# Choosing experts by sorted values, tile by tile, inside the attention steps of an unrolled pipeline

## What was changed

The maximum, the first place and the second place of each token are no longer made by comparisons over the group. VectorE's `max` returns the eight values of a token in falling order, and `max_index` their places; both run for one tile at a time, within step t + 24 of the pipeline. In each group there remain the differences to the best value, the exponential, the weights and the comparison of the two places with the experts' numbers. The first group's work is split over steps 50 and 52. The second rows of the last tile, so far made by GpSimd, are made by VectorE in step 52. All steps are unrolled.

```diff
-ATT = [(-3, TB + 8, False), (TB + 8, NT - 4, True),
-       (NT - 4, NT + 6, False), (NT + 6, NT + TB, True), (NT + TB, NT + TB + 7, False)]
+ATT = [(-3, NT + TB + 7, False)]
...
-                trh2=on(u - 4), logit=on(u - 5))
+                trh2=on(u - 4), logit=on(u - 5), pick=on(u - 6))
...
-                if on["second"]:
+                if on["second"] and s.rep + -LAG - 3 < NT - 1:
...
+            def pick_values(t):
+
+                dve.wait_ge(lgc, t + 1)
+                V.max(ranked[:, t, :], logits[:, t, :]).then_inc(max_d, 1)
+
+            def pick_places(t):
+
+                dve.wait_ge(max_d, t + 1)
+                V.max_index(place_of[:, t, :], ranked[:, t, :], logits[:, t, :]).then_inc(pick_d, 1)
+
+            def choose_pair(lo, hi):
+
+                n = hi - lo
+                dve.wait_ge(pick_d, hi)
+                best = ranked[:, lo:hi, :]
+                TT(over[:, lo:hi, :], best, best[:, :, 0:1].to_broadcast([P, n, E]), ALU.subtract).then_inc(r_act, 1)
+                TT(pair[:, lo:hi, :, :], place_of[:, lo:hi, 0:2].unsqueeze(3).to_broadcast([P, n, 2, E]),
+                   e_id[:, :].unsqueeze(1).unsqueeze(1).to_broadcast([P, n, 2, E]), ALU.is_equal)
+
+            def choose_weights(lo, hi):
+
+                n = hi - lo
+                part = 1 if hi == NT else 0
+                dve.wait_ge(act_pre, 5 + part)
+                second = ex[:, lo:hi, 1]
+                ws = pair_w[:, lo:hi, :]
+                link(RED(total[:, lo:hi], ex[:, lo:hi, :], AX, ALU.add))
+                link(V.scalar_tensor_tensor(den[:, lo:hi], total[:, lo:hi], TOPW_EPS, second, ALU.mult, ALU.add))
+                link(V.tensor_scalar(den[:, lo:hi], den[:, lo:hi], 1.0, None, ALU.add))
+                link(V.reciprocal(ws[:, :, 0], den[:, lo:hi]))
+                link(TT(ws[:, :, 1], ws[:, :, 0], second, ALU.mult))
+                link(TT(pair[:, lo:hi, :, :], pair[:, lo:hi, :, :], ws.unsqueeze(3).to_broadcast([P, n, 2, E]), ALU.mult))
+                TT(wgt[:, lo:hi, :], pair[:, lo:hi, 0, :], pair[:, lo:hi, 1, :], ALU.add).then_inc(r_dve, 1)
+
+            def last_rows(o):
+
+                t = NT - 1
+                dve.wait_ge(norm2, t + 1)
...
+                link(TT(h2[t % 2][:, :], xn2[t % 2][:, :], mod_all[:, B - 1, 2, :], ALU.mult))
+                TT(h2[t % 2][:, :], h2[t % 2][:, :], mod_all[:, B - 1, 1, :], ALU.add).then_inc(h2_last, 1)
...
                     V.tensor_scalar(den_m[:, :, :], o_ps[:, :, P:], DEN_EPS, None, ALU.max).then_inc(dmax, 1)
+                    if on["pick"]:
+                        pick_values(s.t(o - 6))
                     dve.wait_ge(dmax, s.t(o + 1))
                     V.reciprocal(den_r[:, :, :], den_m[:, :, :]).then_inc(drec, 1)
+                    if on["pick"]:
+                        pick_places(s.t(o - 6))
...
                 if s.rep == NT + LAG:
                     dve.wait_ge(plink_s, 13)
-                    choose(0, EARLY)
+                    choose_pair(0, EARLY)
+                if s.rep == NT + LAG + 2:
+                    last_rows(s)
+                    choose_weights(0, EARLY)
+                if on["pick"] and not on["att"]:
+                    pick_values(s.t(-LAG - 6))
+                    pick_places(s.t(-LAG - 6))
...
             steps(dve, step, ATT)
-            choose(EARLY, NT)
+            pick_values(NT - 1)
+            pick_places(NT - 1)
+            choose_pair(EARLY, NT)
+            choose_weights(EARLY, NT)
```

More of the change, by code:

```diff
@@ L18 @@
 F32, F32R = mybir.dt.float32, mybir.dt.float32r
-BF16, I32 = mybir.dt.bfloat16, mybir.dt.int32
+BF16, I32, U32 = mybir.dt.bfloat16, mybir.dt.int32, mybir.dt.uint32
 ALU = mybir.AluOpType
@@ L185, in build_program @@
         logits = sb("logits", [P, NT, E])
-        small = [sb(f"small{i}", [P, NT]) for i in range(8)]
-        rev = sb("rev", [P, E])
+        ranked, place_of = sb("ranked", [P, NT, E]), sb("place_of", [P, NT, E], U32)
+        total, den, pair_w = sb("total", [P, NT]), sb("den", [P, NT]), sb("pair_w", [P, NT, 2])
+        e_id = sb("e_id", [P, E], U32)
         wgt = sb("wgt", [P, NT, E])
@@ L256, in build_program @@
         own.close()
-        big = [sb(f"big{i}", [P, NT, E]) for i in range(8)]
+        over, ex = sb("over", [P, NT, E]), sb("ex", [P, NT, E])
+        pair = sb("pair", [P, NT, 2, E])
         valI, val = sb("valI", [P, 2 * P], I32), sb("val", [P, 2 * P])
@@ L286, in build_program @@
         qT_ps = bank[4][:, D:2 * D]
-        ex = bank[5][:, :]
+        exf = bank[5][:, :]
         oT_ps = [bank[7][:, 0:D], bank[5][:, 0:D]]
@@ L317, in build_program @@
         tr_h2, h2T_d, lg_d, lgc = sem("tr_h2"), sem("h2T_d"), sem("lg_d"), sem("lgc")
+        max_d, pick_d, h2_last = sem("max_d"), sem("pick_d"), sem("h2_last")
         r_dve, r_act, r_pe = sem("r_dve"), sem("r_act"), sem("r_pe")
@@ L373, in step @@
                     o = -LAG - 4
-                    wait(sp, h2_d, s.t(o + 1))
+                    wait(sp, h2_d, min(s.t(o + 1), NT - 1))
+                    if s.t(o) == NT - 1:
+                        sp.wait_ge(h2_last, 1)
                     sp.dma_start(h2_t[s.t(o)], h2[s.par(o)][:, :]).then_inc(st_h2[s.par(o)], 16)
@@ L462, in _ @@
                            allow_small_or_imprecise_dtypes=True).then_inc(plink_s, 1)
-            nc.gpsimd.iota(rev[:, :], pattern=[[-1, E]], base=E, channel_multiplier=0,
+            nc.gpsimd.iota(e_id[:, :], pattern=[[1, E]], base=0, channel_multiplier=0,
                            allow_small_or_imprecise_dtypes=True).then_inc(plink_s, 1)
@@ L584, in exp_logits @@
                 act.wait_ge(r_act, 2 if hi == NT else 1)
-                nc.scalar.activation(big[1][:, lo:hi, :], big[0][:, lo:hi, :], ACT.Exp).then_inc(act_pre, 1)
+                nc.scalar.activation(ex[:, lo:hi, :], over[:, lo:hi, :], ACT.Exp).then_inc(act_pre, 1)
             def copy_v(s):
@@ L634, in step @@
                     wait(act, neg_d, s.t(0))
-                    nc.scalar.activation(ex, neg[:, :], ACT.Exp, scale=-1.0).then_inc(exp_d, 1)
+                    nc.scalar.activation(exf, neg[:, :], ACT.Exp, scale=-1.0).then_inc(exp_d, 1)
                 if on["proj"]:
@@ new lines, in last_rows, with first_stats @@
+            def last_rows(o):
+                t = NT - 1
+                dve.wait_ge(ld_all, 3 * B * 16)
+                dve.wait_ge(norm2, t + 1)
+                dve.wait_ge(st_h2[t % 2], t // 2 * 16)
+                dve.wait_ge(tr_h2, t - 1)
+                link(TT(h2[t % 2][:, :], xn2[t % 2][:, :], mod_all[:, B - 1, 2, :], ALU.mult))
+                TT(h2[t % 2][:, :], h2[t % 2][:, :], mod_all[:, B - 1, 1, :], ALU.add).then_inc(h2_last, 1)
+            def first_stats(s):
+                wait(dve, ld_x[s.par(3)], (s.half(3) + 1) * 16)
+                V.bn_stats(st1[:, :], x_in[s.par(3)][:, :]).then_inc(bn1, 1)
@@ L826, in choose, with variance2, between @@
+            def variance2(s, o):
+                variance(st2, mv2, bn2, ag2, s.t(o + 1))
+                wait(dve, scale2, s.t(o - 1))
+                finish_stats(mv2, nm2[s.par(o)], ve2[s.par(o)], ag2, stat2, s.t(o + 1))
+            def between(s):
+                return stages(s)["qkv"] and stages(s)["scale2"]
+            TT, RED = V.tensor_tensor, V.tensor_reduce
             def choose(lo, hi):
@@ L909, in step @@
                     wait(dve, kv_d, s.t(-1))
-                    V.scalar_tensor_tensor(feat[:, :], rot[s.par(-1)][:, :], 0.0, ex, ALU.max, ALU.add).then_inc(feat_d, 1)
+                    V.scalar_tensor_tensor(feat[:, :], rot[s.par(-1)][:, :], 0.0, exf, ALU.max, ALU.add).then_inc(feat_d, 1)
                 if on["att"]:
@@ L1382, in step @@
                         pe.wait_ge(dve_pre, 6)
-                    wait(pe, h2_d, s.t(o + 1))
+                    wait(pe, h2_d, min(s.t(o + 1), NT - 1))
+                    if s.t(o) == NT - 1:
+                        pe.wait_ge(h2_last, 1)
                     wait(pe, h2T_d, s.t(o))
```

## The computation

```python
h = _layernorm(x) * (1 + ca) + sa
x = x + ga * attention(h)                 # linear attention, elu + 1 features, rotary places
h = _layernorm(x) * (1 + cb) + sb
logits = h @ router_w.T                   # (4096, 8)
probs = softmax(logits)
topw, topi = top_k(probs, 2)
topw = topw / (topw.sum(-1) + 1e-6)
# of each expert the 640 pairs with the largest weight are kept
eo = (silu(disp @ wg) * (disp @ wu)) @ wd
x = x + gb * (weighted sum of each token's kept experts)
```

## Baseline

| | |
|---|---|
| time, median of three runs | 638.24 us |
| time of the profiled execution | 636.71 us |
| its span | 634.9 us |
| TensorE busy | 559.0 us (88%) |
| VectorE busy | 451.7 us (71%) |
| ScalarE busy | 327.9 us (52%) |
| GpSimd busy | 270.6 us (43%) |
| mean granted clock of TensorE | 0.945 |

### Its profile

One profiled execution on the slowest core, in us unless ns is written; L12 is line 12 of the kernel. 1 busy time (PEld: TensorE's weight loads), 2 busy tenths in 40 slices (PEclk: granted clock), 3 DMA queues, 4 the chain that ended last, 5 costly groups with the idle time before them and its releaser, 6 DMA issues.

```text
span 634.9 us, 13174 instructions
## 1 busy us (share of the span) xinstructions
PE 559.0 (88%) x3887; PEld 520.2 (82%) x3887; DVE 451.7 (71%) x1237; ACT 327.9 (52%) x749; POOL 270.6 (43%) x406
## 2 busy tenths in 40 slices
PE   5999899999899322399999999999999999999993
PEld 4677778888677211299999999999999999999993
DVE  4688799897777877877667577677676776666441
ACT  4688778886445334035444545445444454454331
POOL 5788757776778300403035053061080260441321
PEclk9999999999999655589999999999999999999998
DMA  6322469544565730333627336347166165360312
GB/s 173 99 70 81 126 182 278 172 133 153 188 186 180 235 72 1 84 100 85 198 55 157 115 86 146 95 101 185 37 126 197 39 125 162 85 141 4 39 18 26
DMA packets 92474, 75.21 MB, mean 118 GB/s; under 512 B 12156, under 2 KB 89094, under 8 KB 92424
## 3 DMA queue, kind: packets, MB, share of 16 engines
q1 hardware_dynamic: 82344, 57.39, 29.9%
q0 software_dynamic: 8992, 15.90, 13.4%
q10 hardware_dynamic: 1088, 1.31, 0.6%
HBM read 52.41 MB, written 22.16 MB: 117 GB/s over the span
## 4 chain that ended last, share of the span: by engine, by line
PE 61%; DVE 14%; issue 5%; POOL 2%; ACT 2%; DMA 2%; DVEq 0%; POOLq 0%; SPq 0%; ACTq 0%
PE bank L1469 29%; PE bank L1483 14%; PE bank L1504 4%; PE bank L1377 3%; PE bank L1278 2%; DVE hit L969 2%; PE bank L1519 2%; PE bank L1445 1%; DVE x L929 1%; DVE st L931 1%; DMA w_raw<-wd 1%; PE bank L1357 1%; PE bank L1366 1%; PE bank L1426 1%; DMA xg<-h_rows,g_idx 1%
## 5 line engine op out<-in xcount | busy, mean ns | idle before, releaser
L535 POOL DMA_INDIRECT xg<-h_rows,g_idx x40 | 44.2, 1104 | 243.1 <-DVE g_idx L1095 233.3
L1469 PE MATMUL bank<-xT_h,w_h 128*128 128x320 f32 x448 | 140.4, 313 | 1.0 <-DVE xT_l L1124 1.0
L1469 PE MATMUL bank<-xT_l,w_h 128*128 128x320 f32 x448 | 138.8, 310 | 0.0
L1469 PE MATMUL bank<-xT_h,w_l 128*128 128x320 f32 x448 | 138.8, 310 | 0.0
L707 ACT CAST hid_h<-hid 128x320 fp32r<-128x320 f32 x112 | 51.5, 460 | 86.6 <-DVE hid L1152 86.6
L545 POOL DMA_INDIRECT out<-yo,s_idx x40 | 67.3, 1683 | 59.7 <-DVE yo L1217 26.6
L1469 PEld LDWEIGHTS bank<-xT_h,w_h 128*128 128x128 f32 x448 | 85.0, 190 | 1.7 <-issue 1.4
L703 ACT ACTIVATE act_g<-bank 128x320 f32<-128x320 f32 x112 | 49.0, 437 | 71.2 <-PE bank L1469 70.7
L1469 PEld LDWEIGHTS bank<-xT_l,w_h 128*128 128x128 f32 x448 | 85.0, 190 | 0.0
L1469 PEld LDWEIGHTS bank<-xT_h,w_l 128*128 128x128 f32 x448 | 84.9, 189 | 0.0
L1157 DVE TENSOR_TENSOR hid_l<-hid,hid_h 128x320 fp32r<-128x320 f32 x112 | 54.9, 490 | 36.3 <-ACT hid_h L707 36.1
(11 more groups left out here) (223 smaller groups left out, 1286.9 us busy)
## 6 DMA issues: line engine op xcount, KB each, us to landing
w_raw<-wg SPq DMA_DIRECT2D x32, 256.0 KB, 3.3
w_raw<-wu SPq DMA_DIRECT2D x32, 256.0 KB, 4.7
w_raw<-wd SPq DMA_DIRECT2D x16, 512.0 KB, 5.6
x_in<-x SPq DMA_DIRECT2D x32, 128.0 KB, 2.1
q_store<-qT SPq DMA_DIRECT2D x32, 128.0 KB, 2.1
q_in<-q_store SPq DMA_DIRECT2D x32, 128.0 KB, 2.1
x_re<-x SPq DMA_DIRECT2D x32, 128.0 KB, 2.1
out<-x SPq DMA_DIRECT2D x32, 128.0 KB, 1.9
```

The costliest lines, as they stand in the source:

```text
L535: nc.gpsimd.indirect_dma_start(out=xg[par][:, a, :], out_offset=None, in_=h2_rows, in_offset=bass.IndirectOffsetOnAxis(ap=g_idx[par][:, a: ...
L1469: last = MM(bank[2 * h + m][:, 0:HCAP], W[i][:, f, at:at + P], XT[j][:, k, cols], start=n == 0, stop=n == 3 * KC - 1)
```

## Expected

It took VectorE's round from step 38 and the tail as bounds. 638.2 - 2.4 (loops) - 1.2 (tail) + 1.9 (picks) = 636.5 us, leaned to 636.2 us, range 633.0 to 639.4.

## On the chip

New time over old: 0.9964, so close to no change.

| | before | after |
|---|---|---|
| time, median | 638.24 us (17 runs) | 636.19 us (17 runs, 633.56 to 638.62) |
| ratio | | 0.9964, 95% interval 0.995 to 0.9977 |
| time of the profiled execution | 636.71 us | 633.56 us |
| its span | 634.9 us | 631.6 us |

The change makes the kernel faster by 0.36%, between 1.5 and 3.2 us.

The account below looks back on a forecast made before the run.

Parts of the forecast that it names:

- The loops: Hardware loops removed: ten steps save 0.21 us each, 2.1 us; four looped mixed steps perhaps 0.3 us; 2.4 us gained.
- The gap of a looped step to an unrolled one: In the attention-only steps: two steps take 5.43 us inside the loop, 5.01 us outside, so 0.21 us a step.
- The picks: Two operations on 8 values in each step from 24 on: 1.6 us in twelve attention-only steps, 0.3 us in mixed ones.
- a step is a round through VectorE, which is nearly full: From step 38 on, with only second-half attention left, VectorE was claimed to bound each step.
- the estimate of 0.13 us a step: In twelve attention-only steps from 38: first pick hidden in the denominators' latency, second mostly exposed, 1.6 us in all.
- The tail: From last logits' copy to weights: 4.0 us for some seventeen operations becomes 2.8 us for eleven, 1.2 us gained.
- The forecast's lean of 0.3 us for a less crowded tail: In the tail: the first group's pair test leaves it less crowded, so 636.2 us was preferred to 636.5 us.
- the last tile's rows on VectorE give nothing: In the tail: no gain, as the last tile's transpose starts right behind the logits of tile 30.
- The forecast for both picks fully in VectorE's round: Slower case: picks cost 0.45 us in twelve steps, 0.3 us in eight mixed; half the loops' gain returns; 641.9 us.

## Looking back

### Why the prediction came true in its total, and which step of it missed

Put together from the traces, in us. The mixed stretch runs from the sum of step 23 to that of step 28, the attention-only stretch from 37 to 50, the tail from the last sum to the finished weights.

| | mixed | attention only | tail | time, median |
|---|---|---|---|---|
| before | 26.93 | 35.00 | 12.51 | 638.24 and 638.57 |
| only unrolled | 26.65 | 33.59 | 12.51 | 637.08 |
| the change | 26.49 | 33.63 | 11.28 | 636.19 |
| the change again | 26.40 | 33.55 | 11.30 | 635.53 |
| the change, picks doubled | 26.53 | 33.75 | 11.29 | 636.74 |
| the change, last rows on GpSimd | 26.78 | 33.77 | 11.31 | 635.21 |

The stages are of one profiled execution each, the times medians of 5 to 29.

**The main cause.** The kernel gets faster in two places that don't touch each other. The removed hardware loops give 0.2 to 0.5 us in the mixed stretch and 1.2 to 1.5 us in the attention-only one. The new choice of experts gives 1.2 us in the tail. Unrolling alone made the kernel 1.6 us faster (ratio 0.9975, 0.9961 to 0.9988); the whole change, in two series, 2.3 and 3.0 us (ratios 0.9964 and 0.9953). The stages of the change add to 3.0 and 3.2 us in its two traces.

**The loops, forecast 2.4 us: measured 1.7 us where they alone were removed**, and 1.4 to 2.0 us in the four traces that also have the new choice. The gap of a looped step to an unrolled one was read rightly: 5.43 us against 5.01 us for two steps. The chain of waits of the kernel before shows where it sat. In a looped step VectorE had the data and waited for its own queue, at the loop's end (line 101, the `Fori`) and at the waits for values kept in registers (line 87):

```profile
183.29 0.15 issue
183.43 0.06 DVEq L101
183.50 0.05 issue
183.54 0.19 DVE den_m L914
...
184.39 0.05 DVEq L87
...
184.48 0.04 DVEq L87
...
184.57 0.44 DVE x L929
```

The Trainium skill, in "Advanced Engine Details and Errata", section "Control Flow Timing", states about 108 ns for a compare-and-branch and 51 ns for a branch. The rows above have 0.26 us at the loop's end, once in an iteration, and they show too that the branch isn't the whole: the waits against registers add to it. From the sum of step 37 to that of step 49 the changed kernel became 1.95 us shorter, 32.50 to 30.55. But in the last step 0.6 us were given back, 0.4 us of it by a store (the rest is that unrolled steps are long and short in turn): the last sum overwrites a buffer that the store still reads, and this store landed 3.6 us after its issue instead of 1.8 us, while a packet of the instruction queue passed. The four traces with the new choice have it, with 3.6 to 3.8 us to landing and 0.4 to 0.6 us lost over the last two steps (5.36 to 5.61 us instead of 5.00 us). With unrolling alone the same store took 3.3 us and landed just before TensorE was done, so its last two steps took 5.05 us; there another store, issued at 186.19 us with 3.42 us to landing, makes an inner step 2.92 us long, and steps 37 to 49 gained 1.67 us only. The looped kernel had no instruction packet in all its steps 39 to 49. The forecast had no such term.

**The picks, forecast 1.9 us of cost: measured none.** This is the step that missed: "a step is a round through VectorE, which is nearly full". The steps without any pick took 30.83 us from 37 to 49, those with one pair 30.49 and 30.55 us, those with two pairs 30.57 us. VectorE is busy for 20.7 us of the 25.1 us from step 39 to 49, but unrolled it doesn't set the round. (Looped it did: the chain of waits above runs through VectorE's operations and its queue alone.) The chain of waits of the changed kernel, from one sum to the sum of two steps later:

```profile
192.69 0.44 DVE x L998
...
193.15 0.44 DVE st L1000
...
193.73 0.19 DVE mv L805
...
194.02 0.15 DVE nm L810
...
194.31 0.55 POOL rs L507
...
194.94 0.20 POOL sh L509
...
195.28 0.39 issue
195.67 0.36 ACT h2T L661
...
196.07 0.61 PE bank L1444 x4
196.69 0.98 PE bank L1455 x4
...
197.69 0.44 DVE x L998
```

A round of 5.00 us spans two steps and goes through four engines: the statistics of a tile, GpSimd's power, the norm and the copy that ScalarE does in order, the logits and the projection that TensorE does in order. The picks and the attention weights of VectorE are not on it; ahead of the sum at 192.69 us VectorE stood idle for 0.28 us. With unrolling alone, and so without any pick, a round took 5.01 us as well (194.80 to 199.81). That the unrolled steps of the kernel before also took 5.01 us for two was in the forecast, and should have raised the question what sets that number. The trace of before held the answer: its chain of waits already goes through GpSimd, ScalarE and TensorE once the loop ends (from 197.06 us on). So the estimate of 0.13 us a step priced the operations well and put them on the wrong path.

**The tail, forecast 1.2 us: measured 1.20 to 1.23.** The size is right, the account of it only in the main. The forecast took all the 4.0 us from the logits' copy to the weights for a chain of some seventeen small operations, which eleven would replace at 0.21 us each and 0.04 us a link. The rows of VectorE before show nineteen, and they start 0.34 us after the copy's end at 214.04 us, when the first group's work ends:

```profile
214.38 0.20 DVE L838 TENSOR_REDUCE small<-logits 128x6 f32<-128x48 f32 x1
```

So three amounts make up the change's 1.23 us. The chain itself went from 3.65 us (214.38 to 218.03) to 2.57 us (211.84 to 214.41), 1.08 us. The wait for the first group went from 0.34 us to 0.03 us, as that group's work is less and is split over two steps. And 0.16 us were lost ahead of both, as the copy started 8.51 us behind the last sum (203.13 to 211.64) instead of 8.35 us (205.52 to 213.87). With unrolling alone the copy ended at 213.06 us and the chain began at 213.73 us: there the logits came 0.3 us sooner than before, counted from the last sum, and the weights did not, as VectorE was still at the first group. The forecast's lean of 0.3 us for a less crowded tail had no number behind it, but names this wait. That the last tile's rows on VectorE give nothing also held: with these rows on GpSimd the tail was 11.31 us against 11.28 and 11.30 us, as TensorE's transposes of the last tile wait for the logits ahead of them. No run has the split without the new operations, so the share of each in the wait is not known.

**The total.** 636.2 us was forecast and 636.19 us measured, the second series lay at 635.53 us. That the first is met to the hundredth is luck. The picks were priced 1.9 us too dear and the loops 0.4 to 1.0 us too generously; with both put right the terms give 2.6 to 3.2 us where 2.0 us was forecast. The first series, with its 1.5 to 3.2 us, allows either; the second, with 2.2 to 3.9 us, the larger gain alone. The forecast for both picks fully in VectorE's round, 641.9 us, is also added up wrongly: its own terms (5.4 and 2.4 us for the picks, 1.2 us for half the loops' gain, 1.2 us for the tail) give 643.6 us. What is left open is whether the passing instruction packet delays the store; the two stand together in five traces, and no run moved the one without the other.

### What to carry to other kernels

An engine that is busy for 82% of a steady step (VectorE's 20.7 us of the 25.1 us from step 39 to 49) is not thereby the one that sets it: follow the chain of waits from one instance of an instruction to the next, over as many steps as it takes to come back to the same place, before small work is priced. Small independent operations cost nothing here while the round goes through other engines: two more in each step, and four more, left it at 5.00 us. A hardware loop's end and its waits against registers are worth unrolling away where they stand on an engine's path, and the gain is to be checked against what straight code brings with it, here instruction packets beside a store that a step waits for. The tail behind the last tile is counted in links, and from the moment at which the engine is free to start them.

### What the runs showed of the hardware

Sorting 8 values in each of 128 partitions (`MAX8`) took 0.16 us and finding their places 0.15 us behind a load of 0.03 us. In a step each of these three starts 0.02 to 0.17 us behind the operation ahead of it, and the step's length doesn't change. In the tail, where the places wait for the values and nothing lies between, the three take 0.44 us together (211.84 to 212.28).

A store of 128 KB took 1.8 us from issue to landing as a rule in the attention-only steps and 3.56 us where one packet of the instruction queue, 1.4 us of one DMA engine, fell beside it; for about 1.0 us of it the core's whole traffic was 10 to 30 GB/s. The Trainium skill, in "DMA: Bandwidth & Descriptors", section "Queues, rings and completion order", states that an engine takes turns between its queues packet by packet. The trace fits, without naming the engine: the packet ran from 199.8 to 201.2 us, and the 1.0 us of slow traffic began as it ended. Straight code is not free in this sense: there were six instruction packets from the sum of step 39 to that of step 49 after the change and none before.

Stretches with the same instructions differ from kernel to kernel: steps 19 to 23 took 20.06 or 20.07 us in three of the traces and 20.85 to 20.95 us in the other three, and differences of that size between two spans say nothing of a change elsewhere. Steps 28 to 37 took 34.16 to 34.28 us in five traces and 35.57 us in the one with the last rows on GpSimd, where the granted clock of TensorE was at its lower level, 1.2 GHz, from 162 to 165 us; in the others it stayed at the upper one, 2.4 GHz, until the tail.

In the tail the clock fell to the lower level 4.1 us behind the last sum before the change and 3.6 us after it, behind a pause of TensorE of 1.6 us before and 2.1 us after; the logits of tile 29, just behind the pause, took 0.61 us before, still at the upper level, and 0.92 us after, across the fall. This stands beside the 0.16 us by which the last logits came later; no run shows it as the cause.
